# A two-half mixture-of-experts and attention kernel: stream kept on chip, set-up merged into the first dispatch, first half's expert results stored as blocks and gathered in attention's loop

## The edit

The stream stays in one on-chip tile (`stream`) from the first load of `x` to the output. `setup` becomes a class whose loads and splits run inside the first dispatch's block. The statistics of the norm and the root on POOL are made per pair of batches inside the dispatch's loop, and the block table is built during the last pair. The first half's expert stage stores each block of results as it is with one plain DMA on SP, and does one of its subtractions on POOL; attention's fills (memsets) run at its start on DVE. A table `found_at` says where each token's results lie. The first collect is replaced by `attention_start`, which gathers the results of three batches; the other 13 are gathered by POOL inside attention's loop, three batches ahead. The factor 0.5 moves into the experts' weights. The last collect has eight load buffers instead of three, and stores from ACT's queue. The core of the diff:

```diff
+class Setup:                      # load, load_weights, high, low, clear, masks: called by dispatch
...
+    def load(self, sp):
+        for k in range(NB):
+            to, of = self.x_in[k]
+            sp.dma_start(to, of).then_inc(self.x_parts[k // 2], 16)
+            if k == 3:
+                sp.dma_start(self.own_gate[:], dram["w_gate"].rearrange("p (e f) -> p e f", f=F)).then_inc(self.own_loaded, 16)
...
+    def which(self, n):
+        if n == -2 * STILES:
+            return range(0, self.OWN)
+        return [i for i in (self.OWN + n,) if n >= 0 and i < len(self.splits)]
...
 class AttentionFront:
+    def fetch(self, pool, b, first, last):
+        need(pool, self.collected, b.count(1, -1))
+        for n in range(first, last):
+            t, choice = divmod(n, 2)
+            row = self.slots[:, b.k // 2, choice, b.par * NT + t:b.par * NT + t + 1]
+            self.nc.gpsimd.indirect_dma_start(self.both[b.par][:, t, choice, :], None, self.results,
+                                              bass.IndirectOffsetOnAxis(ap=row, axis=0))\
+                .then_inc(self.both_loaded[b.par], 16)
+
+    def collect(self, eng, add, b):
+        eng.wait_ge(self.both_loaded[b.par], b.half(16 * 2 * NT, 16 * 2 * NT))
+        add(self.x_of(b), self.x_of(b), self.both[b.par][:, :, 0, :], ALU.add).then_inc(self.half_added, 1)
+        eng.wait_ge(self.half_added, b.count(1, 1))
+        add(self.x_of(b), self.x_of(b), self.both[b.par][:, :, 1, :], ALU.add).then_inc(self.collected, 1)
...
 def dispatch (POOL)
-            pool.wait_ge(var_ready, 1)
-            nc.gpsimd.tensor_tensor(moment["rstd"][:], moment["var_eps"][:], w.minus_half[:], ALU.pow).then_inc(rstd_ready, 1)
+            for j in range(AHEAD):
+                root(j)
             for j in range(NPAIR):
+                if j > 0 and j + AHEAD - 1 < NPAIR:
+                    root(j + AHEAD - 1)
                 pool.wait_ge(rows_ready, j + 1)
...
 def dispatch (DVE)
-            norm_all()
+            norm(0)
+            shift(0)
...
+                    if s == 2 and shared_pair(j + 3):
+                        norm(j + 3)
+                    if s == 4 and shared_pair(j + 3):
+                        shift(j + 3)
+                    if (j, s) == (NPAIR - 1, 1):
+                        block_table()
...
 def experts (SP, POOL, DVE)
+            def store(i):
+                sp.wait_ge(y_ready, i + 1)
+                sp.dma_start(queue.results[i * BLK:(i + 1) * BLK, :].rearrange("(p t) d -> p t d", t=NT), y[i % 3][:])\
+                    .then_inc(sent[i % 3], 16)
...
+                if in_place and i >= 4:
+                    store(i - 4)
...
+            for i in range(NBLK if in_place else 0):
+                pool.wait_ge(high_ready, i + 1)
+                need(pool, down_done, i - 1)
+                nc.gpsimd.tensor_tensor(low[i % 2][:], hidden[i % 2][:], high[i % 2][:].bitcast(F32), ALU.subtract)\
+                    .then_inc(low_ready, 1)
...
+            for buffer, value in fills:
+                V.memset(buffer, value).then_inc(filled, 1)
...
 def collect
-        RING = 3
+        RING = 8
...
+def attention_start (POOL)
+            front.fetch(pool, begin, 0, 8)
+            front.fetch(pool, second, 0, 2)
+            front.centre(pool, begin)
+            front.root(pool, begin)
+            front.scale(pool, begin, 0)
+            front.fetch(pool, second, 2, 4)
+            front.x_rest(pool, begin)
+            front.fetch(pool, second, 4, 6)
+            front.operand_low(pool, begin, "q")
+            front.operand_low(pool, begin, "k")
...
 def attention (POOL, one batch)
                 split_max(b, 1, 0 if is_first else uses(a, "m3") + 1)
+                if there(d):
+                    front.fetch(pool, d, 0, 3)
                 pack_max(b, 1, uses(b, "m1") + 1)
+                if there(d):
+                    front.fetch(pool, d, 3, 5)
...
+                if there(d):
+                    front.fetch(pool, d, 5, 8)
                 pack_max(b, 3, uses(b, "m3") + 1)
...
+                if there(d):
+                    front.collect(pool, G.tensor_tensor, d)
```

More of the change, by code:

```diff
@@ L209, in __init__, with statistics @@
         self.var_eps, self.rstd = sb("var_eps", [P, NT]), sb("rstd", [P, NT])
-def statistics(nc, dve, x_in, n, x_in_loaded, stats_done, var_ready, applied, steps_applied):
+def statistics(nc, dve, x_of, n, collected, stats_done, var_ready, applied, steps_applied):
     V = nc.vector
@@ L217, in norm_stats @@
     def norm_stats(b):
-        dve.wait_ge(x_in_loaded[b.par], b.half(16, 16))
+        dve.wait_ge(collected, b.count(1, 1))
         for t in range(NT):
-            last = V.bn_stats(n.stats[:, t, :], x_in[b.par][:, t, :])
+            last = V.bn_stats(n.stats[:, t, :], x_of(b)[:, t, :])
         last.then_inc(stats_done, 1)
@@ L250, in __init__ @@
         pair = lambda make, n, *a: [make(f"{n}{i}", *a) for i in range(2)]
-        self.x_in = pair(sb, "x_in", [P, NT, D])
+        self.stream, self.both = stream, pair(sb, "both", [P, NT, 2, D])
         self.centred, self.xn = sb("centred", [P, NT, D]), sb("xn", [P, NT, D])
@@ L382, in __init__, with dispatch @@
         self.so_far = sb("so_far", [P, E], BF16)
-        self.slots = [sb(f"slots{i}", [P, 2, NT2], U32) for i in range(XRING)]
-def dispatch(nc, name, w, src, mid, queue):
-    LAG = 2
+def dispatch(nc, name, w, mid, queue, start=None):
+    LAG, AHEAD = 2, 3
     with ExitStack() as ctx:
@@ L445, in _ @@
         def _(sp):
-            for k in range(NB):
-                sp.dma_start(mid[:, k * NT:(k + 1) * NT, :], src_b[k]).then_inc(x_loaded[k // 2], 16)
+            if start:
+                start.load(sp)
             sp.dma_start(queue.rows[E * CAP:E * CAP + SPARE * BLK, :], queue.pad[E * BLK:(E + SPARE) * BLK, :]).then_inc(padded, 16)
+            if start:
+                start.store_pack(sp)
             sp.wait_ge(table_ready, 1)
@@ L455, in _ @@
                 sp.wait_ge(scattered[i], SCATTERS * 16 * len(range(i, NPAIR, XRING)))
+            if start:
+                start.wait_stored(sp)
         @block.tensor
@@ L518, in rank, with count @@
                                  start=False, stop=True).then_inc(ranked, 1)
+            def count():
+                pe.wait_ge(so_far_ready, NPAIR + 1)
+                nc.tensor.matmul(p_route[:, 0:E], w.ones[:], g.so_far[:], start=True, stop=True).then_inc(counted, 1)
+            if start:
+                start.constants_loaded(pe)
             for j in range(-2, NPAIR + 1):
@@ L522, in _ @@
                     n = 2 * STILES * j + s
+                    if start and n == 0:
+                        start.shared_ready(pe)
                     if shared_pair(j):
@@ L538, in _ @@
                         rank(j + 1)
-            pe.wait_ge(so_far_ready, NPAIR + 1)
-            nc.tensor.matmul(p_route[:, 0:E], w.ones[:], g.so_far[:], start=True, stop=True).then_inc(counted, 1)
+                    if (j, s) == (NPAIR - 1, 0):
+                        count()
         @block.scalar
@@ L589, in tanh @@
                 nc.scalar.activation(g.tanh[:], g.z[:], ACT.Tanh, scale=0.5).then_inc(tanh_ready, 1)
+            if start:
+                start.load_weights(act)
             for j in range(-2, NPAIR + 1):
@@ L593, in _ @@
                     n = 2 * STILES * j + s
+                    if start:
+                        start.high(act, n)
                     if shared_pair(j):
@@ L617, in _, with root @@
         def _(pool):
-            pool.wait_ge(var_ready, 1)
-            nc.gpsimd.tensor_tensor(moment["rstd"][:], moment["var_eps"][:], w.minus_half[:], ALU.pow).then_inc(rstd_ready, 1)
+            def root(j):
+                here = slice(j * NT2, (j + 1) * NT2)
+                pool.wait_ge(var_ready, j + 1)
+                nc.gpsimd.tensor_tensor(moment["rstd"][:, here], moment["var_eps"][:, here], w.minus_half[:], ALU.pow)\
+                    .then_inc(rstd_ready, 1)
+            if start:
+                start.clear(pool)
+            for j in range(AHEAD):
+                root(j)
             for j in range(NPAIR):
+                if j > 0 and j + AHEAD - 1 < NPAIR:
+                    root(j + AHEAD - 1)
                 pool.wait_ge(rows_ready, j + 1)
@@ new lines, in _, with norm @@
+            STEPS = 3
+            def norm(j):
+                here = slice(j * NT2, (j + 1) * NT2)
+                m = {n: a[:, here] for n, a in moment.items()}
+                if start:
+                    start.x_loaded(dve, j)
+                for t in range(NT2):
+                    last = V.bn_stats(stats[:, j * NT2 + t, :], mid[:, j * NT2 + t, :])
+                last.then_inc(measured, 1)
+                even_mean, even_m2, odd_mean, odd_m2 = (stats[:, here, i] for i in (1, 2, 4, 5))
+                dve.wait_ge(measured, j * STEPS + 1)
+                V.tensor_tensor(m["mean_sum"], even_mean, odd_mean, ALU.add)
```

(261 more changed lines are left out.)

366 lines of the change are left out of this document (151 added, 215 removed).

## What the kernel has to compute

```python
def _L0_ffn_ref(hidden_states, gate_w, w_gate, w_up, w_down, sw_gate, sw_up, sw_down):
    scores = softmax(x @ gate_w.T)                       # 8 experts
    topk_w, topk_i = top_k(scores, 2)
    topk_w = topk_w / (topk_w.sum(-1) + 1e-20) * 2.5
    g = silu(x @ w_gate[e]) * (x @ w_up[e])              # 128 -> 176, per expert
    y = sum over the two chosen e of topk_w * (g @ w_down[e])
    return y + silu(x @ sw_gate) * (x @ sw_up) @ sw_down # shared, 128 -> 352

def _L0_attn_ref(x, ...):                                # 16 heads of 8
    attn = softmax(q @ k.T / sqrt(8)) * head_mask
    return (attn @ v) @ Wo.T + bo

x = x + 0.5 * _L0_ffn_ref(_layernorm(x), ...)
x = x + _L0_attn_ref(_layernorm(x), ...)
x = x + 0.5 * _L0_ffn_ref(_layernorm(x), ...)
```

## Where the time went without the edit

| | us |
|---|---|
| median of 2 runs | 1915.53 (1913.67 to 1917.38) |
| the profiled execution | 1912.43, its span 1910.6 |
| first load of `x` in the first dispatch | at 34.4 |
| first norm applied, first dispatch | at 63.8 |
| last row scatter ends, first dispatch | by 255 |
| last store of expert results issued, first half | at 492.8 |
| first load of the first collect | at 500.5 |
| first score of attention's loop | at 571.1 |
| last store of attention issued | at 1400.5 |
| first norm applied, second dispatch | at 1432.2 |
| last store of expert results issued, second half | at 1857.6 |
| first load of the last collect | at 1865.3 |

### Its profile

The page is one execution under the profiler, slowest core; times in us unless marked ns, Lnnn a source line. Parts: engine busy times, 40 slices in busy tenths (PEclk is TensorE's granted clock), DMA queues, the critical chain, the costliest instruction groups (busy, mean ns, idle before and its releaser), DMA issues. The chain is left out here.

```text
span 1910.6 us, 26280 instructions
## 1 busy us (share of the span) xinstructions
PE 1385.7 (73%) x8134; PEld 781.4 (41%) x8134; DVE 1402.0 (73%) x2707; ACT 1104.1 (58%) x1685; POOL 878.1 (46%) x982
## 2 busy tenths in 40 slices
PE   0588838888027888888888888888827886688850
PEld 0466626666012333333333333333206664566630
DVE  3587838888338888888888888888636786688852
ACT  1465526666014777777777777776716563466640
POOL 0477727777362323222232332221124777377764
PEclk9999969999557999999999999999967898899985
DMA  8011147776361111111111111111030112676637
GB/s 292 37 52 52 51 147 224 225 225 197 121 213 47 53 53 53 50 45 53 53 53 52 47 31 42 53 47 48 13 133 31 51 52 84 195 223 224 222 122 264
DMA packets 85562, 202.22 MB, mean 106 GB/s; under 512 B 21136, under 2 KB 22768, under 8 KB 85104
## 3 DMA queue, kind: packets, MB, share of 16 engines
q1 hardware_dynamic: 60896, 160.55, 25.4%
q0 software_dynamic: 22272, 38.87, 6.0%
q10 hardware_dynamic: 2256, 1.13, 0.3%
HBM read 117.61 MB, written 63.68 MB: 95 GB/s over the span
## 5 line engine op out<-in xcount | busy, mean ns | idle before, releaser
L1553 DVE TENSOR_REDUCE attn_neg_max<-attn_p_score 128x2 f32<-128x1024 f32 x512 | 623.5, 1223 | 129.0 <-PE attn_p_score L1296 126.9
L1423 ACT ACTIVATE attn_exps<-attn_p_score 128x1024 f32<-128x1024 f32 x512 | 520.1, 1025 | 215.1 <-PE attn_p_score L1282 213.2
L958 POOL DMA_INDIRECT results<-own_y,own_to_row x312 | 312.2, 1001 | 149.7 <-issue 103.9
L625 POOL DMA_INDIRECT rows<-send_rows,send_slots x256 | 264.8, 1034 | 115.0 <-issue 77.2
L1296 PE MATMUL attn_p_score<-k_pack,q_pack 32*128 32x512 f32 x1024 | 259.8, 506 | 53.0 <-ACT attn_exps L1423 36.1
L1313 PE MATMUL attn_p_o<-attn_exps,values 128*32 128x512 f32 x2048 | 276.3, 611 | 8.5 <-ACT attn_o_raw L1429 3.4
L1282 PE MATMUL attn_p_score<-q_pack,k_pack 32*128 32x512 f32 x1024 | 251.9, 501 | 1.5 <-DVE attn_neg_max L1553 1.5
L1282 PEld LDWEIGHTS attn_p_score<-q_pack,k_pack 32*128 32x128 f32 x1024 | 94.5, 184 | 264.7 <-issue 236.8
L1500 POOL DMA_DIRECT2D q_pack<-attn_max_rows x128 | 74.4, 583 | 240.1 <-ACT attn_max_rows L1417 240.1
L1296 PEld LDWEIGHTS attn_p_score<-k_pack,q_pack 32*128 32x128 f32 x1024 | 95.8, 185 | 107.7 <-ACT attn_exps L1423 90.4
L568 ACT ACTIVATE send_rows<-mid,send_shift,send_rstd 128x128 f32<-128x128 f32 x128 | 52.3, 481 | 111.6 <-DVE send_shift L652 78.2
(11 more groups left out here) (259 smaller groups left out, 3068.9 us busy)
## 6 DMA issues: line engine op xcount, KB each, us to landing
own_own<-own_weights SPq DMA_DIRECT2D x78, 640.0 KB, 4.1
own_rows<-rows SPq DMA_DIRECT2D x78, 264.0 KB, 3.6
sum_both<-results SPq DMA_DIRECT2D x32, 512.0 KB, 4.9
q_pack<-attn_q_high SPq DMA_DIRECT2D x32, 256.0 KB
k_pack<-attn_k_high SPq DMA_DIRECT2D x32, 256.0 KB
own_weights<-weights_pack SPq DMA_DIRECT2D x1, 5120.0 KB, 14.1
results<-own_y,own_to_row POOLq DMA_INDIRECT x312, 3.3
rows<-in_pad SPq DMA_DIRECT2D x16, 264.0 KB, 3.5
```

Of the source, the lines that this page charges most:

```text
L625: nc.gpsimd.indirect_dma_start(queue.rows, bass.IndirectOffsetOnAxis(ap=g.slots[j % XRING][:, choice, t:t + 1], axis=0), rows[j % XRING][: ...
L958: nc.gpsimd.indirect_dma_start(queue.results, bass.IndirectOffsetOnAxis(ap=to_row[i % 4][:, t:t + 1], axis=0), y[i % 3][:, t, :], None).th ...
L1423: nc.scalar.activation(exps[n % len(exps)][:], score_bank("exp", b, n)[:], ACT.Exp, scale=inv_sqrt)\
L1553: V.tensor_reduce(neg_max[g % 2][:, j:j + 2, t], score_bank("max", b, n)[:], AX.X, ALU.max, negate=True).then_inc(max_read, 1)
```

## Timing with the edit

The kernel now needs 2.9% less time.

The changed kernel took 1860.34 us, median of 2 runs (1857.45 to 1863.23), against 1915.53 us before: ratio 0.971, 95% interval 0.964 to 0.979. It is faster by 55 us where 103 us were forecast. The profiled execution took 1863.23 us, its span is 1861.3 us.

The account below looks back on a forecast made before the run. The prediction argued stage by stage, with POOL setting the pace where rows go through indirect DMAs. Its terms, -18 -37 -17 -22 -9 = -103 us, gave 1812 us, 1772 to 1852 in 8 of 10 cases.

Parts of the forecast that it names:

- The roots in the dispatch loop: Dispatch loop: the splits and five roots of some 2 us each burden a loop paced by POOL.
- POOL as the pace of the dispatch before: Dispatch before the change: POOL's indirect DMAs set the pace, 1.34 us each, some 21 us per pair of batches.
- The first dispatch: Start and loop: first norm applied near 15 us instead of 63.8, less splits and roots in the loop; net -37 us.
- The second dispatch: Wait from 1400.5 to 1432.2 us for store, load, statistics and root shrinks to about 10; with loop roots net -17 us.
- The first expert stage: Relieved POOL and DVE give about 0.5 us a block over 39 blocks, plus store tail, less moved memsets: about -18 us.
- Between experts and attention: Stretch from 500.5 to 571.1 us becomes about 48: 24 gathers at 1.3 us plus front work on POOL; -22 us.
- Attention's loop: POOL gets 8 gathers and two adds a batch, some 13 us, but is two to three tenths busy; nothing charged.
- strongest way to slower: Attention's loop: the 13 us delay POOL's maximum rows in 13 batches, costing 165 us, about 1977 us; slower overall had 0.03.
- The last collect: Last stage: eight load buffers gain perhaps 9 us.

## Afterwards

### Why the prediction was wrong

It forecast 1812 us, 1772 to 1852, and 1860 us were measured. The direction was right, but only about half of the gain came. Between the two traces the forecast is short by 54 us: 37 in the two dispatches, 9 between experts and attention, 7 in the first expert stage and 5 in attention's loop, less some 4 that came elsewhere.

- **The roots in the dispatch loop: the step that failed.** The prediction counted five small roots on POOL (the root is the norm's inverse square root) as their own length, some 2 us each, and took the loop to be paced by POOL's scatters. The length was near (1.67 us), the place was not looked at. Put between the scatters of two pairs, the root closed a ring: DVE's shift (the norm's offset) waits for the root, the root waits behind 16 scatters, and the next scatters wait for the slot table (the rows of DRAM that they write to), which stands behind the shift in DVE's queue. The pairs then came at 25.7 us instead of 21.2. First norm to last scatter grew by 27.5 and 25.3 us in the two dispatches, and most of what the shorter starts had gained was lost. The forecast's nets leave only some 12 and 5 us for these two stretches. **This is the main cause of the small result**: with statistics and root made one pair earlier, the same instructions took 1828.9 us instead of 1860.3, DVE's 11.4 us of waiting for the root between 1390 and 1550 us were gone, and the two stretches grew by 11.2 and 8.3 us only; with only the statistics taken out of the loop, the pace stayed at 25.8 us. The ring rests on queues that keep their order: a variance ready at 83.6 us got its root at 90.75, right behind a scatter. The Trainium skill, PSUM — Partial Sum Buffer, section "Engine vs sequencer instructions", says of three engines, GpSimdE and VectorE among them, that their "queues are strict FIFO". The trace agrees with it in this pair.
- **POOL as the pace of the dispatch before: held.** With statistics and roots ahead of the loop POOL issued one scatter after another, 0.3 us apart, and first to last scatter took 167.9 us, against 170.2 before the change. The Trainium skill, Perfetto Trace Analysis, section "What 'DMA-bound' means", says that a DMA-bound kernel can be bound on the sequencer track of the engine that issues, when it is solid with DMA slices. The trace agrees nearly: POOL's row in this loop shows a scatter for 1.0 of every 1.3 us, while the 16 DMA engines were busy for 0.16 of the time from 1400 to 1500 us.
- **The first dispatch: -37 forecast, -15.9 measured to its last scatter** (-43.4 for the start, +27.5 for the loop). The start was near the forecast: first norm at 20.4 us instead of the 15 guessed, and the loop behind it is the step that failed.
- **The second dispatch: -17 forecast, -1.5 measured to its last scatter** (-26.8 and +25.3). Its start gained more than the 22 us counted.
- **The first expert stage: -18 forecast, -11.2 measured with the seam ahead of it.** First to last projection went only from 206.5 to 201.0 us over 38 blocks, 0.14 us a block instead of 0.5, though DVE and POOL were relieved. POOL's busy share fell from 75 to 25% and DVE's from 86 to 72%, so behind their pace another limit, at 5.29 us a block, stood only 0.14 us away, where the prediction had room for 0.5. In the changed kernel PE runs one matmul after another with one gap of 0.9 us ahead of each block's first projection, 17.0 us of 100 (before 19.1). The tail of stores after the last projection fell from 18.5 to 9.0 us. The memsets that were moved to this stage stand on DVE ahead of the first block's subtraction and end at 255.0 us, 9 us after the block's high part was begun on ACT at 245.9; the seam grew by 3.7 us. What causes PE's gap stays open: no run changed it.
- **Between experts and attention: -22 forecast, -12.7 measured.** From first gather to first score 61.7 us went by instead of the 48 estimated, and 3.8 us came back at the seam ahead of the gathers. The estimate added POOL's own work and left out its waits. In the stretch from 469 to 531 us POOL was busy for only 36.8 us, with 6.0 us of gaps between its gathers; it waited 8.7 us for DVE's variance and 6.4 us for ACT's high parts. The longest of these waits, 6.2 us, is for the second batch's variance: that batch's last two gathers stand on POOL behind the first batch's norm and were issued at 498.4 and 499.6 us, and DVE began to add them at 503.5.
- **Attention's loop: nothing charged, and that nearly held.** POOL rose from two or three tenths busy to four or five. The loop took 826.4 and 831.8 us in two executions of the changed kernel, 828.8 to 832.3 in three with only the dispatches edited, and 826.7 before, so 0 to 6 us more. The 165 us that the prediction named as its strongest way to slower did not come.
- **The last collect: -9 forecast, -10.7 measured.** What the eight buffers gave and what the move of its stores to ACT's queue gave was not separated.

### What to carry to other kernels

A short instruction moved into another engine's queue costs its place, not its length: look at what stands ahead of it there, who waits for its result, and whether that one in turn feeds the queue. If the walk comes back to where it began, the loop's period is the sum of the ring's parts. The cure is to make the operand one round earlier, without moving any work off an engine: here that alone gave 31 us.

### What was not expected of the hardware

The root (a power) on POOL took 10.6 us for 64 columns, 1.67 us for 8 and 1.05 us for 4, so eight calls of 8 columns cost only 2.8 us more than one of 64 (13.4 against 10.6 us). The 104 gathers that POOL issues during attention left DVE's maxima, 1223 ns each, at 1223 ns, and ACT's exponentials at 1025 ns, as they were before.
